# Column sums spread by a memory round trip instead of f32 products, and one scaling of h moved between engines

**Profiler page.** One profiled execution on the slowest core, in us unless ns is written; L12 is line 12 of the kernel. 1 busy time (PEld: TensorE's weight loads), 2 busy tenths in 40 slices (PEclk: granted clock), 3 DMA queues, 4 the chain that ended last, 5 costly groups with the idle time before them and its releaser, 6 DMA issues.

```text
span 2038.7 us, 45568 instructions; the slowest of 8 cores (2025.3 to 2038.7 us)
## 1 busy us (share of the span) xinstructions
PE 1907.0 (94%) x16068; PEld 721.9 (35%) x16068; DVE 1043.8 (51%) x2069; ACT 1526.1 (75%) x1768; POOL 120.4 (6%) x178
## 2 busy tenths in 40 slices
PE   3999999999989999968999999999999999999995
PEld 1444444444433444423333333323332233332232
DVE  3565656656477888825757553433333333222325
ACT  1545555555424555577999999999999999999992
POOL 1101010110000000010000000000000000000000
PEclk8999999999999999988999999999999999999998
DMA  9898777777534666662333333233233333233221
GB/s 226 229 246 228 218 229 246 242 229 223 169 131 137 204 205 199 197 163 67 109 109 96 105 125 104 85 120 115 92 99 108 115 115 94 95 115 105 73 84 63
DMA packets 153635, 301.38 MB, mean 148 GB/s; under 512 B 16580, under 2 KB 69828, under 8 KB 150856
## 3 DMA queue, kind: packets, MB, share of 16 engines
q1 hardware_dynamic: 123208, 205.66, 32.8%
q0 software_dynamic: 30208, 92.81, 16.1%
HBM read 248.07 MB, written 58.74 MB: 150 GB/s over the span
## 4 chain that ended last, share of the span: by engine, by line
PE 59%; ACT 16%; DVE 8%; issue 8%; DMA 8%; DVEq 0%; ACTq 0%; POOL 0%; SPq 0%; POOLq 0%
ACT Pb L946 13%; PE psS L703 12%; PE pb L671 11%; PE pb L726 10%; PE pb L773 9%; DMA gt<-WfT 6%; PE pb L581 4%; PE pb L739 4%; PE psS L553 3%; PE pb L755 2%; DVE bst L969 2%; DVE pa L995 1%; ACT kab L849 1%; PE psS L538 1%; PE pb L569 1%
## 5 line engine op out<-in xcount | busy, mean ns | idle before, releaser
L946 ACT ACTIVATE Pb<-psS,bias 128x1024 bf16<-128x1024 f32 (+1 forms) x1056 | 1070.5, 1115 | 43.4 <-PE psS L705 41.0
L703 PE MATMUL psS<-Q_sb,Kr 64*128 64x512 bf16 (+11 forms) x1280 | 403.4, 343 | 32.9 <-ACT Pb L946 29.7
L705 PE MATMUL psS<-Q_sb,Kr 64*128 64x512 bf16 (+11 forms) x1280 | 406.7, 346 | 0.0
L726 PE MATMUL pb<-Pb,Vr 128*32 128x512 bf16 (+12 forms) x5120 | 327.0, 345 | 1.6 <-DVE ua L1173 1.3
L773 PE MATMUL pb<-Tp,hcol 128*128 128x512 fp8e4 x1024 | 301.1, 385 | 0.0
L703 PEld LDWEIGHTS psS<-Q_sb,Kr 64*128 64x128 bf16 x1280 | 103.5, 93 | 450.1 <-issue 450.1
L581 PE MATMUL pb<-Wv_sb,xnT 128*128 128x512 bf16 x1024 | 237.8, 386 | 13.9 <-DMA Wv_sb<-Wv 13.9
L553 PE MATMUL psS<-xnT,Wk_sb 128*128 128x512 bf16 x1024 | 234.8, 383 | 3.8 <-ACT kab L849 2.4
L1283 DVE TENSOR_TENSOR Pb<-Pb,masks 128x128 bf16<-128x128 bf16 (+1 forms) x288 | 60.2, 215 | 341.4 <-ACT Pb L946 339.3
L671 PE MATMUL pb<-xoT,wft 128*128 128x512 bf16 x1024 | 226.3, 379 | 1.6 <-ACT kab L849 1.6
L739 PE MATMUL pb<-Pb,ones_b 128*32 128x512 bf16 (+13 forms) x2560 | 209.4, 340 | 0.0
(11 more groups left out here) (121 smaller groups left out, 1680.6 us busy)
## 6 DMA issues: line engine op xcount, KB each, us to landing
Kr<-K_dram SPq DMA_DIRECT2D x160, 256.0 KB, 2.9
Vr<-V_dram SPq DMA_DIRECT2D x160, 256.0 KB, 3.6
xt<-x_kv SPq DMA_DIRECT2D x64, 512.0 KB, 6.3
tab<-tabk SPq DMA_DIRECT2D x16, 1024.0 KB, 7.6
gt<-WfT POOLq DMA_DIRECT2D x32, 512.0 KB, 8.3
K_dram<-kr SPq DMA_DIRECT2D x64, 256.0 KB, 4.2
V_dram<-Vst SPq DMA_DIRECT2D x32, 512.0 KB, 8.2
gt<-WpT POOLq DMA_DIRECT2D x32, 512.0 KB, 6.8
```

Source lines behind the costliest of these rows:

```text
L703: e.matmul(b[:, off:off + width], Kr[0:64, k0:k0 + 128], Q_sb[0:64, qc + q0:qc + q0 + width], start=True, stop=True, skip_group_check=True)
L705: mm = e.matmul(b[:, 512 + off:512 + off + width], Kr[64:128, k0:k0 + 128], Q_sb[64:128, qc + q0:qc + q0 + width], start=True, stop=True, ...
L726: e.matmul(cv[c:c + 32, q0:q0 + width], Vr[:, v0_ + c:v0_ + c + 32], P[:, 512 * h + off:512 * h + off + width], start=first, stop=last, ti ...
L946: e.activation(out=Pb[n % NP][:].rearrange("p (h t) -> p h t", h=2)[:, :, 0:w], in_=psS[n % 2][:].rearrange("p (h t) -> p h t", h=2)[:, :, ...
```

**Timings so far.**

| | us |
|---|---|
| median of 3 runs (2041.54 to 2045.3) | 2041.57 |
| span of the profiled execution | 2038.7 |
| its slowest and fastest core | 2038.7 and 2025.3 |
| TensorE products, busy | 1907.0 (94%) |
| ScalarE busy | 1526.1 (75%) |
| VectorE busy | 1043.8 (51%) |

**Computes.**

```python
xn = layernorm(x)                                  # x: 2 x 8192 x 1024
Q, K, V = xn @ Wq + bq, xn @ Wk + bk, xn @ Wv + bv
Q, K = rope(Q, K)                                  # then 16 heads of 64
s = causal_softmax(Q @ K.T / 8) @ V @ Wo + bo
h = gelu(xn @ ternary(W_fc).T)                     # 4096 wide
h = (h - mean(h)) * rsqrt(var(h) + eps) * ln_w + ln_b
g = silu(h @ ternary(W_proj).T)
y = x + s * g
```

**Patch.** The 16 diagonals, their products and the four copies out of PSUM go away. Instead GpSimd's queue writes `colT` to a small tensor in memory, element by element, and two loads read it back, each row broadcast to 128 partitions, into `acc1` and `acc0`. `colT` has its columns in another order for this. The scaling of the last tile of h (hc = 31) moves from ScalarE, behind the exponentials of period 0, to VectorE, behind the last squares. Side work starts in period 8 instead of 10.

```diff
-J0, J1, J2 = 10, ENDP[15] + 8, NPER - 6
+J0, J1, J2 = 8, ENDP[15] + 8, NPER - 6
+    c_dram = nc.dram_tensor("c_dram", [2, D], F32)
 # sync: the store of h, and the condition that the stage of h is over
-            e.wait_ge(s_hw, hc + 1)
+            if hc < HCN - 1:
+                e.wait_ge(s_hw, hc + 1)
+            else:
+                e.wait_ge(s_hl, 1)
             e.dma_start(out=h_dram[hc], in_=hw[hc % 2][:]).then_inc(q_h[hc % 2], 16)
 # gpsimd
+        e.wait_ge(s_ct, 1)
+        e.dma_start(out=bass.AP(c_dram, 0, [[1, 128], [128, 16]]), in_=colT[:], allow_slow_non_contiguous=True).then_inc(q_cs, 16)
         e.wait_ge(q_h[0], 16 * HCN // 2)
         e.wait_ge(q_h[1], 16 * HCN // 2)
         load_h(0)
+        e.wait_ge(q_cs, 16)
+        for w, acc in enumerate((acc1, acc0)):
+            e.dma_start(out=acc[:], in_=bass.AP(c_dram, w * D, [[0, 128], [1, D]])).then_inc(q_cb, 16)
         load_h(1)
 # tensor
-        def spread_column_sums(i):
-            e.wait_ge(s_dg, i + 1)
...
-            e.matmul(side[1][:, 128 * b:128 * (b + 1)], ones_f[:], dg[i % 2][:], start=True, stop=True,
-                     skip_group_check=True).then_inc(s_cp, 1)
-                if b == 1:
-                    e.wait_ge(s_cc, 4)
-                        if 9 <= j < 17:
-                            spread_column_sums(2 * j - 18)
-                            spread_column_sums(2 * j - 17)
 # scalar
-            if j == 0:
-                scale_h(HCN - 1)
 # vector
+        e.wait_ge(q_h[1], 16 * (HCN // 2 - 1))
+        e.tensor_scalar_mul(hw[1][:], hb[1][:], lnwc[:, HCN - 1:HCN]).then_inc(s_hl, 1)
         e.wait_ge(s_cs, HCN)
-        e.reduce_sum(colT[:].rearrange("p (b w) -> p b w", w=2),
+        e.reduce_sum(colT[:].rearrange("p (w b) -> p b w", w=2),
                      psS[1][:, 0:48].rearrange("p (b w k) -> p b w k", w=2, k=3), axis=AXX).then_inc(s_ct, 1)
-        def diagonal(i):
...
-            e.tensor_scalar_mul(dg[i % 2][:], identb[:], colT[:, k:k + 1]).then_inc(s_dg, 1)
-        def copy_columns(i):
...
-            e.tensor_copy(out=d[:, 512 * (i % 2):512 * (i % 2) + 512], in_=side[1][:]).then_inc(s_cc, 1)
 # gate_read(0)
-                e.wait_ge(s_cc, 4)
+                e.wait_ge(q_cb, 32)
 # vector, main loop
-            if 9 <= j < 17:
-                diagonal(2 * j - 18)
-                diagonal(2 * j - 17)
-            if j in (10, 12, 14, 16):
-                copy_columns((j - 10) // 2)
```

More of the change, by code:

```diff
@@ L278, in build @@
     s_hw = S("h_scaled")
+    s_hl = S("last_h_scaled")
     s_hs = S("h_sums_pe")
@@ L300, in build @@
     s_ct = S("col_sums_copied")
-    s_dg = S("col_diagonals")
-    s_cp = S("c_rows_pe")
-    s_cc = S("c_rows_copied")
+    q_cs = S("q_col_sums_out")
+    q_cb = S("q_col_sums_by_partition")
     q_wo = S("q_wo")
@@ L355, in ffn1_over @@
         e.wait_ge(s_hs, HCN)
-        e.wait_ge(s_hw, HCN)
+        e.wait_ge(s_hw, HCN - 1)
+        e.wait_ge(s_hl, 1)
     def sync_program(e):
@@ L1153, in token_stats @@
             e.tensor_sub(varc[:], varc[:], meanc[:]).then_inc(s_sd, 1)
-        def diagonal(i):
[L1156 to L1160, removed]
-            e.tensor_scalar_mul(dg[i % 2][:], identb[:], colT[:, k:k + 1]).then_inc(s_dg, 1)
-        def copy_columns(i):
-            e.wait_ge(s_cp, 4 * (i + 1))
-            d = (acc1, acc1, acc0, acc0)[i]
-            e.tensor_copy(out=d[:, 512 * (i % 2):512 * (i % 2) + 512], in_=side[1][:]).then_inc(s_cc, 1)
         def unit_copy(u):
@@ L1238, in gate_in @@
             e.wait_ge(s_gi, k + 1)
+            if k == 0:
+                e.wait_ge(s_sa, 2)
             e.scalar_tensor_tensor(out=g, in0=g, scalar=rstdc[:, t:t + 1], in1=acc0[:, c],
```

**Forecast.** ScalarE's exponentials were taken to bound the attention stage, starved by TensorE's waits for diagonals. 21 + 2 - 0.7 - 3 - 1 = 18 us gained gave 2023 us, 2016 to 2033 in 8 of 10 cases.

**Outcome.** The edit cost 1.2% of the run time.

The kernel after is slower. Its runs took 2055.0, 2068.2 and 2080.3 us, against 2041.7 us (median of 4) before; the ratio is 1.0117, with a 95% interval of 1.0083 to 1.0151. So the cores lie 37.6 us apart, where they were 13.4 us apart before.

The account below looks back on a forecast made before the run.

Parts of the forecast that it names:

- What bounds the stage: Attention stage: ScalarE's exponentials, about 1 us each, set the pace; a microsecond won here reaches the end.
- What the removal brings: Between 868 and 960 us: without diagonals, f32 products and copies, 2 of ScalarE's 23.3 us waiting stay; 21 us gained.
- 2 from the scaling: Between two exponentials: scaling h takes ScalarE 2.00 us; moving it to VectorE gains 2 us.
- a later bias: On VectorE, the moved scaling runs ahead of the bias the first exponential needs; 0.7 us given back.
- a wait for the first load of h: Side work starts two periods earlier, at about 889 us, when hcol has probably not landed; 3 us of waiting.
- disturbance: Later in the stage: the extra megabyte of memory traffic disturbs other work, perhaps 1 us lost.
- the rows' idle share: Over the 92 us from 868 to 960: ScalarE then idles about 2.3%, as later, so 2 us of waiting stay.
- the memory way: A 4-byte-element write and two broadcast loads, first read some twenty periods later, should hide; no cost in the sum.
- The way to the other side: GpSimd's queue: slow element write delays hcol 20 us or more, TensorE stalls at period 8; about 2044 us; slower 0.03.
- The give-back: At period 8: TensorE's in-order stall for delayed hcol gives back all the gain, at about 2044 us.

**Why the prediction was wrong.**

**What bounds the stage: right.** The prediction said that ScalarE's exponentials set the pace and that a microsecond won there reaches the end. (The page of the kernel before has ScalarE at 7 tenths in its eighteenth and nineteenth slices, and at 9 from the twentieth on.) With the write in runs of 64 B, ScalarE waits 5.9 us for scores in the stretch around the change instead of 23.3, and the kernel takes 2025.5 us against 2040.7.

**What the removal brings: right, a little high.** The forecast had 21 us from the diagonals and products and 2 from the scaling, less 4.7 for a later bias, a wait for the first load of h and disturbance, 18 us in sum. With everything of the change kept but the way in which the write is cut up, 15 us are measured (ratio 0.9928, interval 0.9903 to 0.9954). The 21 us took the rows' idle share for 2.3%, where 195.76 of 200 us give 2.1%, which changes nothing in the sum; they came out at about 17 (23.3 to 5.9 us of waiting), the 3 us of waiting for the load of h at 2.1 us at most. The scaling move alone gave 0.9978 (interval 0.9934 to 1.0021), not distinguishable from 1.

**That the memory way should hide: the step that failed.** The prediction put the element write and its loads at no cost in its sum, because their first reader comes some twenty periods later. That is true of their reader and says nothing of their neighbours. The main cause of the slowdown is the write of 8 KB as 2048 elements of 4 bytes, issued beside the store of the last tile of h and the store of the sums by token. On the slowest core it was open for 23 us (15 to 23 us over the cores), and the two stores beside it were complete only after 18 us, where the store of the sums had needed about 2. Written in 128 runs of 64 B, the same bytes land in 2.6 to 4.0 us and the kernel goes from 2068 us to 2025.5, all loads and waits being the same. (In that version the entries come back in another order; it measures the cost and is no replacement.)

On this the Trainium skill, "DMA: Bandwidth & Descriptors", Queues, rings and completion order, says that the increment of a completion semaphore lands only after every earlier write of that DMA engine, across its queues. By that rule the stores of SyncE's queue wait for those pieces of GpSimd's element write that stand ahead of them on the same DMA engine. The trace agrees in part: the 16 KB store took 17.87 us, 8 us of them with no DMA traffic shown, but it was complete 4.6 us ahead of the write itself. The Trainium skill, "DMA: Bandwidth & Descriptors", Rules for kernel authors, says that a transfer whose last dimension is not contiguous becomes one descriptor per element; the issue of the write took 1.18 us of GpSimd, and 0.55 in runs of 64 B, which fits, but no run here shows the number of descriptors.

**What the wait was for: missed altogether.** The prediction looked for trouble at the first load of h, and priced it at 3 us. It does wait (16.6 us on the slowest core), but the end is set by another reader of memory that the diff does not touch: the sums of h, stored and then read back in 4096 pieces of 4 bytes, which the token statistics of period 7 need. Their load, held back by the slow store, went out behind the 1 MB load of h on six of eight cores and then took 24 to 45 us instead of 5 to 9; ScalarE stood 42.0 us for it on the slowest core. On the two cores where it still went first it took 12 us. With the large loads held until it had landed, the kernel took 2042.5 us: of the 43 us between 2068 and 2025.5 about 26 are this crowding, and about 17 the late stores together with the wait that was put in. The kernel after was timed in another session than the experiments (the kernel before took 2041.7 us in the one and 2040.7 and 2041.6 in the others), and its own runs lie 25 us apart, so the first of the two figures is good to some ten microseconds only.

**The way to the other side: half right.** The prediction named a slow element write ahead of the first load of h, which would delay it by 20 us or more and give all back, at 2044 us, and gave slower a chance of 0.03. The late load came true: TensorE waited 10.6 to 18.5 us for it. But on four of the eight cores the load was issued within 3.5 us of the write and was slow in flight (24 to 26 us, against 17.7 at most before), not held back. The give-back came true in a kernel that was not the one forecast: with the scaling put back on ScalarE the kernel took 2040.7 us, and there ScalarE waited 12.9 us for scores and 12.6 us for the token statistics. The 24 us beyond 2044 are put down to the sums' round trip, which the sentence did not have.

**The sum on the slowest core.** ScalarE waits 42.0 + 4.0 us around the change where it waited 23.3, and is spared 2.0 of scaling: 20.7 us more. The first exponential began at 879.26 instead of 873.11 us, 6.2 us more. Together 26.9 of the 28.0 us between the spans. Of the later start only 0.4 us are the change's (the exponential waits 0.85 us for its bias instead of 0.43). The rest was not traced to the change and looks like this execution's own: in the kernel with the large loads held, which is the same up to this point, the eight cores began at 861.1 to 869.1 us, and here at 864.7 to 879.3.

**Left open.** Why a write in 4-byte pieces is so much slower than a read in them was not taken apart: the two stood on different queues, and the runs do not tell the number of pieces from their size, nor one core's own writes from those of the seven others beside it. It is open, too, why the last tile of h, stored ahead of the write on every core, was complete within 3.5 us of it on four cores and after 15 to 20 us on the other four. The start of side work in period 8 was not varied by itself.

**What to carry to other kernels.**

Before a small transfer goes into a busy moment, count its pieces and list the transfers that are open beside it with readers that wait; that its own result is not urgent proves nothing. Keep the side that writes to memory contiguous, even if only 64 bytes at a time. The reordering then has to go elsewhere, and a scattered read is not free either: 4 to 9 us when little ran beside it, up to 44.6 us in a crowd. Moving the write to a later place saved most of the loss here (2032.0 us), but harmed other loads there. And when a change lets a large load start earlier, look for a small round trip on another queue that used to go ahead of it, and order the two with a wait, not by luck.

**What the runs showed of the hardware.**

- Writing 2048 pieces of 4 B took 11.6 to 23 us from issue to completion over the kernels that issue it ahead of the loads, and 34.5 to 56.8 us behind 5 MB of large loads; 128 pieces of 64 B took 2.6 to 4.0 us.
- Reading 4096 pieces of 4 B took 3.9 us at best, and 24 to 45 us when a load of 1 MB had been issued 1.6 to 6.5 us ahead of it.
- The DMA engines' share in the profile does not show how a transfer stands: on core 6 it was 0.00 from 890 us on, for almost 7 us with three stores still open.
- While the 4-byte pieces were written, the engines showed a share of about 1 at 40 to 50 GB/s, and with the loads of K and V beside them shares of 0.25 to 1.42 at 9 to 17 GB/s.
- The scaling of 128x2048 bf16 by a column took VectorE 0.75 us and ScalarE 2.00.
